# Mixture lists: lines dealt to VectorE and ScalarE in alternating groups, with half the normalised rows and most bias products behind them

## What was changed

The 64 lines become one tile of memory, in 16 quads of four. ScalarE makes quads 2, 5, 8, 11, 14 and 15 (24 lines), VectorE the other ten (40 lines), and TensorE takes the quads in order. ScalarE normalises eight rows of X before its lines and eight after. TensorE makes three of the bias products before the list and four after it, with the last one where it was. The comparison `mine`, which the first tile needs, moves behind the list's index.

```diff
--- before.py
+++ after.py
@@ -2047,7 +2047,7 @@
     mine = room.sb("mine", [P, TILES, E])
     col = room.sb("col", [P, TOP * B, COLS], F32R)
     at_k = tT[:, 2:4].rearrange("p n c q t -> p (n c q t)")[:, 0:TOP * B * E].rearrange("p (k b e) -> p k b e", k=TOP, b=B)
-    lines = [room.sb(f"line{j}", [P, TOP * B // 2, P], F32R) for j in range(2)]
+    lines = room.sb("lines", [P, TOP * B, P], F32R)
     apart = [tT[:, 0].rearrange("p c q t -> p (c q) t"), tT[:, 1].rearrange("p c q t -> p (c q) t")]
     spare = room.sb("spare", [P, COLS])
     index = room.sb("index", [P, COLS], mybir.dt.uint32)
@@ -2113,8 +2113,11 @@
         lo, hi = ENDS[n]
         return range(lo, lo + 1), range(lo + 1, hi)
 
-    def bk(k, b):
-        return k * B + b
+    QUADS = TOP * B // 4
+    BY_SCALAR = (2, 5, 8, 11, 14, 15)
+    BY_VECTOR = [n for n in range(QUADS) if n not in BY_SCALAR]
+    FIRST_ROWS = B // 2
+    FIRST_B2 = 3
 
     with nc.Block() as block:
 
@@ -2206,23 +2209,27 @@
             for n in range(4):
                 act.wait_ge(g_turned, n + 1)
                 nc.scalar.copy(gT[:, n], g_ps[n % 2][0:E]).then_inc(g_copied, 1)
-            for b in range(B):
-                row = X[:, b * D:(b + 1) * D]
-                nc.scalar.activation(row, row, ACT.Identity, scale=rstd[:, b:b + 1],
-                                     bias=offset[:, b:b + 1]).then_inc(x_normed, 1)
+            def norm_rows(some):
+                for b in some:
+                    row = X[:, b * D:(b + 1) * D]
+                    nc.scalar.activation(row, row, ACT.Identity, scale=rstd[:, b:b + 1],
+                                         bias=offset[:, b:b + 1]).then_inc(x_normed, 1)
+
+            norm_rows(range(FIRST_ROWS))
             act.wait_ge(low_ready, 1)
-            for n in range(TOP * B // 8):
+            for n, quad in enumerate(BY_SCALAR):
                 reached(act, line_act_ready, n - 1)
-                at = TOP * B // 2 + 4 * n
                 for q in range(4):
-                    m = nc.scalar.activation(apart[n % 2][:, q], iota, ACT.Square, scale=-1.0, bias=low[:, at + q:at + q + 1])
+                    at = 4 * quad + q
+                    m = nc.scalar.activation(apart[n % 2][:, q], iota, ACT.Square, scale=-1.0, bias=low[:, at:at + 1])
                 m.then_inc(square_ready, 1)
                 act.wait_ge(square_ready, n + 1)
                 for q in range(4):
-                    b = (at + q) % B
-                    m = nc.scalar.activation(lines[1][:, 4 * n + q], apart[n % 2][:, q], ACT.Relu,
-                                             scale=minus_ids[:, b:b + 1], bias=ids[:, b:b + 1])
+                    at = 4 * quad + q
+                    m = nc.scalar.activation(lines[:, at], apart[n % 2][:, q], ACT.Relu,
+                                             scale=minus_ids[:, at % B:at % B + 1], bias=ids[:, at % B:at % B + 1])
                 m.then_inc(line_act_ready, 1)
+            norm_rows(range(FIRST_ROWS, B))
 
             def copy_xT(i):
                 act.wait_ge(x_turned, i + 1)
@@ -2290,21 +2297,22 @@
                                          b2[:], start=True, stop=True)
                 m.then_inc(b2_made, 1)
 
-            for n in range(PAIRS - 1):
-                if n == 4:
-                    pe.wait_ge(slot_ready, 1)
-                    pe.wait_ge(g_copied, 4)
+            for n in range(FIRST_B2):
                 add_b2(n)
-            for k in range(TOP):
-                for b in range(0, B, 4):
-                    pe.wait_ge(col_ready, bk(k, b) // 4 + 1)
-                    if k < 2:
-                        pe.wait_ge(line_ready, bk(k, b) // 4 + 1)
-                    else:
-                        pe.wait_ge(line_act_ready, bk(k - 2, b) // 4 + 1)
-                    for at in range(bk(k, b), bk(k, b) + 4):
-                        m = nc.tensor.matmul(list_ps, lines[k // 2][:, at - k // 2 * 2 * B], col[:, at], start=(at == 0), stop=(at == TOP * B - 1))
+            for quad in range(QUADS):
+                pe.wait_ge(col_ready, quad + 1)
+                if quad in BY_SCALAR:
+                    pe.wait_ge(line_act_ready, BY_SCALAR.index(quad) + 1)
+                else:
+                    pe.wait_ge(line_ready, BY_VECTOR.index(quad) + 1)
+                for at in range(4 * quad, 4 * quad + 4):
+                    m = nc.tensor.matmul(list_ps, lines[:, at], col[:, at], start=(at == 0), stop=(at == TOP * B - 1))
             m.then_inc(list_made, 1)
+
+            pe.wait_ge(slot_ready, 1)
+            pe.wait_ge(g_copied, 4)
+            for n in range(FIRST_B2, PAIRS - 1):
+                add_b2(n)
 
             def turn(i):
                 pe.wait_ge(x_loaded[i % RX], 16 * HT * (i // RX + 1))
@@ -2428,24 +2436,22 @@
                 dve.wait_ge(high_ready, 1)
                 nc.vector.scalar_tensor_tensor(low[:], high[:], -float(P), place[:], ALU.mult, ALU.add).then_inc(low_ready, 1)
                 dve.wait_ge(low_ready, 1)
-                for k in range(TOP):
-                    for b in range(0, B, 4):
-                        at = bk(k, b)
-                        nc.vector.tensor_tensor(col[:, at:at + 4], iota[:, None, 0:COLS].to_broadcast([P, 4, COLS]),
-                                                high[:, at:at + 4, None].to_broadcast([P, 4, COLS]),
-                                                ALU.is_equal).then_inc(col_ready, 1)
-                        if k < 2:
-                            for n in range(b, b + 4):
-                                at = bk(k, n)
-                                m = nc.vector.tensor_scalar(lines[0][:, at], iota, low[:, at:at + 1], ids[:, n:n + 1],
-                                                            ALU.is_equal, ALU.mult)
-                            m.then_inc(line_ready, 1)
-                nc.vector.tensor_tensor(mine[:], owner[:, :, None].to_broadcast([P, TILES, E]),
-                                        iota[:, None, 0:E].to_broadcast([P, TILES, E]), ALU.is_equal).then_inc(mine_ready, 1)
+                for quad in range(QUADS):
+                    at = 4 * quad
+                    nc.vector.tensor_tensor(col[:, at:at + 4], iota[:, None, 0:COLS].to_broadcast([P, 4, COLS]),
+                                            high[:, at:at + 4, None].to_broadcast([P, 4, COLS]),
+                                            ALU.is_equal).then_inc(col_ready, 1)
+                    if quad in BY_VECTOR:
+                        for at in range(4 * quad, 4 * quad + 4):
+                            m = nc.vector.tensor_scalar(lines[:, at], iota, low[:, at:at + 1], ids[:, at % B:at % B + 1],
+                                                        ALU.is_equal, ALU.mult)
+                        m.then_inc(line_ready, 1)
                 dve.wait_ge(list_made, 1)
                 nc.vector.scalar_tensor_tensor(spare[:], list_ps, 0.0, padrow, ALU.is_equal, ALU.mult).then_inc(spare_ready, 1)
                 dve.wait_ge(spare_ready, 1)
                 nc.vector.scalar_tensor_tensor(index[:], spare[:], -1.0, list_ps, ALU.add, ALU.add).then_inc(index_ready, 1)
+                nc.vector.tensor_tensor(mine[:], owner[:, :, None].to_broadcast([P, TILES, E]),
+                                        iota[:, None, 0:E].to_broadcast([P, TILES, E]), ALU.is_equal).then_inc(mine_ready, 1)
 
             nc.vector.memset(places[:], NEG).then_inc(ready, 1)
             route()
```

## The program it belongs to

```python
t = xf * jax.lax.rsqrt(jnp.mean(xf * xf, axis=-1, keepdims=True) + EPS) * norm_w
logits = t @ gate_w.T + gate_b
vals, idx = jax.lax.top_k(logits, TOP_K)                     # TOP_K = 4, 16 experts
gates_k = jax.nn.softmax(vals, axis=-1)
G = jnp.zeros((M, E), x.dtype).at[jnp.arange(M)[:, None], idx].set(gates_k)
h = jnp.einsum('mh,eoh->emo', t, w1) + b1[:, None, :]
a = jnp.minimum(h[..., ::2], LIMIT)
b = jnp.clip(h[..., 1::2], -LIMIT, LIMIT)
act = a * jax.nn.sigmoid(ALPHA * a) * (b + 1.0)
y = jnp.einsum('emi,edi->emd', act, w2) + b2[:, None, :]
delta = jnp.einsum('me,emd->md', G, y)
return x + delta.reshape(B, S, H)
```

## Where the time went without the edit

| what | value |
|---|---|
| median of 3 runs (lowest to highest) | 1764.78 us (1764.14 to 1769.53) |
| the profiled execution: its own time, its span | 1769.08 us, 1767.3 us |
| busy PE / VectorE / ScalarE / GpSimd, whole span | 82% / 63% / 56% / 44% |
| TensorE's granted clock, 1414 to 1468 us | 0.50 |
| the same, 1468 to 1475 us | 0.63 |
| the same, 1475 to 1700 us | 1.00 |
| 16 up products of a tile (L2336), first tile / third tile | 3.75 us / 1.95 us |
| 4 down products of a tile (L2345), first tile / second tile | 1.12 us / 1.03 us |
| GpSimd busy, 1500 to 1600 us | 78.25 of 100 us |

### Its profile

The page is one execution under the profiler, slowest core; times in us unless marked ns, Lnnn a source line. Parts: engine busy times, 40 slices in busy tenths (PEclk is TensorE's granted clock), DMA queues, the critical chain, the costliest instruction groups (busy, mean ns, idle before and its releaser), DMA issues. The chain is left out here.

```text
span 1767.3 us, 29911 instructions
## 1 busy us (share of the span) xinstructions
PE 1440.9 (82%) x9238; PEld 1130.4 (64%) x9238; DVE 1106.0 (63%) x2779; ACT 990.0 (56%) x2393; POOL 778.3 (44%) x640
## 2 busy tenths in 40 slices
PE   6889999999999369999968999987822468999882
PEld 5778888888887235555546766665622457788771
DVE  4555666666655667777636343445679776777774
ACT  4766666666666247777663343423467484555442
POOL 3545656665665121111000166641255305777773
PEclk9999999999999679999977899997955558999996
DMA  4111000000000253223123288841000077999996
GB/s 131 49 60 37 1 1 1 1 1 1 1 1 1 71 131 84 69 69 84 30 85 105 80 217 232 219 111 48 1 0 1 0 259 220 240 240 239 231 242 164
DMA packets 91039, 166.06 MB, mean 94 GB/s; under 512 B 11840, under 2 KB 64720, under 8 KB 88592
## 3 DMA queue, kind: packets, MB, share of 16 engines
q1 hardware_dynamic: 67808, 132.35, 24.3%
q0 software_dynamic: 22656, 31.76, 9.6%
q10 hardware_dynamic: 432, 0.20, 0.0%
HBM read 125.51 MB, written 38.23 MB: 93 GB/s over the span
## 5 line engine op out<-in xcount | busy, mean ns | idle before, releaser
L302 POOL TENSOR_TENSOR all_ctx<-all_ctx,A_sin 128x512 f32<-128x512 f32 x128 | 165.5, 1293 | 233.4 <-ACT all_ctx L332 233.4
L841 DVE TENSOR_REDUCE B_negmax<-bank 128x2 f32<-128x512 f32 x256 | 164.6, 688 | 51.2 <-PE bank L763 49.0
L690 ACT ACTIVATE B_pr<-bank 128x512 f32<-128x512 f32 x256 | 147.9, 602 | 72.0 <-PE bank L754 69.9
L331 ACT COPY all_ctx<-bank 64x512 f32<-64x512 f32 x128 | 74.8, 585 | 180.2 <-DVE A_qT L495 177.2
L2336 PE MATMUL bank<-F_t,F_w 128*128 128x128 f32 x1264 | 155.8, 277 | 0.4 <-ACT F_t L2231 0.4
L2336 PEld LDWEIGHTS bank<-F_t,F_w 128*128 128x128 f32 x1264 | 149.2, 194 | 0.8 <-issue 0.8
L2174 POOL DMA_INDIRECT acc<-all_ctx,F_index x79 | 126.5, 1602 | 46.5 <-ACT all_ctx L2250 14.3
L763 PE MATMUL bank<-B_KS,B_QS 128*128 128x256 bf16 x512 | 102.2, 284 | 18.9 <-DMA B_QS<-spread 14.3
L185 PE MATMUL bank<-A_xT_hi,A_wqk_hi 128*128 128x512 f32 x256 | 108.4, 423 | 11.2 <-DVE A_wqk_lo L464 11.2
L754 PE MATMUL bank<-B_QS,B_KS 128*128 128x256 bf16 x512 | 99.6, 278 | 14.7 <-DMA B_QS<-B_shift 10.1
L2167 POOL DMA_INDIRECT all_ctx<-rows,F_index x79 | 78.0, 987 | 71.5 <-DVE F_index L2448 47.8
(11 more groups left out here) (416 smaller groups left out, 4219.0 us busy)
## 6 DMA issues: line engine op xcount, KB each, us to landing
F_w<-in_m_wb SPq DMA_DIRECT2D x79, 514.0 KB, 4.7
C_lines<-in_f_wb SPq DMA_DIRECT2D x18, 608.0 KB, 5.4
BC_up<-in_f_wb SPq DMA_DIRECT2D x14, 608.0 KB, 4.5
spread<-B_part SPq DMA_DIRECT2D x16, 384.0 KB, 2.8
c_acc<-C_zero SPq DMA_DIRECT2D x2, 2304.0 KB
BC_down<-in_f_wb SPq DMA_DIRECT2D x7, 608.0 KB, 5.4
all_ctx<-in_wqk SPq DMA_DIRECT2D x16, 256.0 KB, 3.2
F_w_all<-in_m_w SPq DMA_DIRECT2D x1, 4096.0 KB, 13.5
```

Source lines behind the costliest of these rows:

```text
L302: nc.gpsimd.tensor_tensor(to, to, sin[:, None, :].to_broadcast([P, BG, P]), ALU.mult).then_inc(turned[i], 1)
L690: nc.scalar.activation(pr[h % (2 * HB)][:], s_ps[h % 2][:], ACT.Exp).then_inc(p_ready, 1)
L841: nc.vector.tensor_reduce(negmax[:, :, g], m_ps[g % 2][:], AX.X, ALU.max, negate=True).then_inc(max_ready, 1)
```

## Measured

The kernel needs nearly the same time, 0.25% less.

| what | before | after |
|---|---|---|
| median (lowest to highest), 20 runs each | 1769.5 us (1760.9 to 1776.89) | 1765.11 us (1758.39 to 1771.06) |
| ratio to the kernel before, 95% interval | | 0.9975 (0.9964 to 0.9985) |
| span of the profiled execution | 1767.3 us | 1764.1 us |

The change gains 0.25%, that is 0.0025 x 1769.5 = 4.4 us, with an interval of 2.7 to 6.4 us. The kernel is faster, as the interval doesn't reach 1, and by less than 0.3%. The median of 1764.78 us in the table of the kernel before came from three runs; over twenty runs that kernel takes 1769.5 us.

A forecast was written before the change was run, and what follows sets the result against it. The last bias addition was taken to release the first turn and the store of X, with GpSimd setting the pace behind the first scatter: 1764.8 - 5 = 1759.8 us, 8 times in 10 between 1755.5 and 1764.5.

The forecast's parts named there:

- the base of the sum: Time of the whole kernel before the change, taken as 1764.8 us, from which 5 us was subtracted.
- The list's new end: Routing part before the gathers: ScalarE and VectorE finish level, list summed near 1453.0 instead of 1462.3, gathers about 9.5 us earlier.
- The forecast of 5 us at the first turn: TensorE's first gathered rows wait for VectorE's last bias addition: start near 1462.6 instead of 1467.7, about 5 us earlier.
- The store and the first scatter: Store of X after the bias additions, for which the first scatter waited 7.29 us, moves by the same 5 us.
- The way to a slower time: TensorE's clock rises later against the loop; four more tiles at the lower level cost about 7.6 us, time 1767.4; slower 0.10.
- GpSimd's gathers and scatters set the pace behind the first scatter: In the loop after the first scatter, GpSimd sets the pace and the 5 us shift reaches the end.

## Looking back

### Why the gain was forecast and the time was not

**The main cause.** The change brings the token list forward by 9.35 us, but the loop over tiles begins when the last addition of the bias (the product of gates and second bias, in pairs of rows) is done. That comes only 5.13 us earlier, since five pairs of bias products, 8.90 us of TensorE, now stand behind the list. Those 5 us are the gain: the kernel takes 0.9975 of its time before, 4.4 us of 1769.5 us. With all bias pairs put behind the list, and the list as early as in the changed kernel, the first turn fell back to its old place and the kernel took 1.0009 of its time before. With GpSimd's first gather held back by 5.0 us instead, the first turn stayed and the kernel took 0.9974. With four bias pairs left out, the first turn came another 4.77 us earlier and the kernel took 0.9949. With all 16 rows normalised ahead of the lines again, 1.48 us of the 5.13 us was left, and the kernel took 0.9984 (0.9968 to 1.0001).

TensorE's own work is the limit that comes next. From its first bias product to the first turn, before and then after (us of the stretch, then busy time and instructions of PE, PEld, DVE, ACT and POOL, clock, DMA share, GB/s):

```profile
1429.77:1467.69 37.92, 28.95 (x98) 24.34 (x97) 25.55 (x71) 30.97 (x81) 3.65 (x4) 0.50 0.49 171
```

```profile
1430.41:1463.21 32.80, 29.61 (x97) 24.71 (x97) 27.87 (x79) 25.34 (x65) 6.81 (x6) 0.50 0.60 208
```

Its work there is nearly the same, but it was idle for 8.97 us before and for 3.19 us after. With the same work on TensorE ahead of the first turn and the same clock, those 3.19 us are all that a still earlier list could gain at the first turn.

**The step that failed: the base of the sum.** The sum read 1764.8 - 5 = 1759.8 us, with a range up to 1764.5 us, and the measured time is 1765.11 us. The gain in it was right within its interval (5 us forecast, 4.4 us measured, 2.7 to 6.4 us). The base was not: 1764.78 us was the median of only three runs, and twenty runs of the same kernel give 1769.5 us, with single runs from 1760.9 to 1776.89 us; 31 more beside the later experiments give 1768.53 us. The base was off by 4.7 us, as much as the gain itself, and 1769.5 - 5 = 1764.5 us would have been 0.6 us from the measured time. That two of the three runs fell that low was bad luck; to trust them was not. There was a sign of it ahead of the result: the profiled execution, from which every term of the sum was read, took 1769.08 us, and the range left it out.

**The list's new end.** The end of the token list was forecast by adding up instructions: ScalarE with six quads of lines at 2.87 us, VectorE with ten quads and sixteen column groups, level at about 1451.7 us, and gathers about 9.5 us earlier. In the trace ScalarE ends its lines at 1452.04 us, 1451.39 us with the later start of the mixture taken off. VectorE ends its last column groups at 1451.51 us, 1450.86 us with that start taken off, so it was some 0.9 us faster than the sum had it. The first gather is 9.35 us earlier.

**What the loop waits for.** That the first turn follows the last bias addition and not the gather was read from one row of the profile before: TensorE's turn, idle for 2.71 us, released by VectorE's addition. The forecast of 5 us at the first turn came from 1.76 us for each of five bias pairs and one addition of 0.61 us; its terms add up to 1462.4 us and not to the 1462.6 us that it gave. 5.13 us was measured. The runs with all bias pairs behind the list and with the gathers held back show that this reading was right.

**The store and the first scatter.** Here the forecast was a little off: the first scatter, which waits for the store of X, was to move by the same 5 us as the first turn, and moved by 6.24 us. The store of X that it waits for begins with the last addition; until the first scatter it took 1479.00 - 1467.66 = 11.34 us before and 1473.41 - 1463.18 = 10.23 us after. Before, three gathers were issued after the store had begun, and after the change one. With the gathers held back, four were, and it took 1474.57 - 1463.64 = 10.93 us. With all bias pairs behind the list one was, and it took 1477.30 - 1467.16 = 10.14 us. That fits a store slowed by gathers beside it, though four gathers cost less than three, and isn't shown by itself. At the last scatter the shift is 4.28 us, so some 2 us was lost again inside the loop, but the loop's own spread is as large (below), and one trace of each kernel can't tell the two apart.

**The way to a slower time.** The forecast's way to a slower kernel was that TensorE's clock would rise later against the loop, at a price of 7.6 us for four tiles. It rose earlier: near 1467 us after the change, 3.8 us behind the first turn, against near 1473 us and 5.3 us before, and the 16 up products of the first tile took 3.13 us instead of 3.75 us. From the first turn to the second tile's up products it took 4.68 us instead of 5.45 us, and this 0.8 us is not in the sum; whether it reached the end isn't shown. The clock isn't what carries the gain: with four bias pairs left out it rose near 1462.6 us, 4.8 us behind the first turn and so later against the loop than after the change, and that kernel was the fastest.

**What stays open.** The first turn and the store of X hang on the same addition, and no run parted them; which of the two carries the shift to the end isn't shown. The trace speaks for the store. The forecast had GpSimd's gathers and scatters set the pace behind the first scatter, and the timeline of the kernel after fits that:

```profile
1476.64 1.59 POOL L2177 DMA_INDIRECT acc<-all_ctx,F_index  x1 [0.30 <-issue]
1478.53 0.99 POOL L2170 DMA_INDIRECT all_ctx<-rows,F_index  x1 [0.30 <-issue]
1479.83 1.59 POOL L2177 DMA_INDIRECT acc<-all_ctx,F_index  x1 [0.30 <-issue]
...
1497.50 0.44 PE L2322 MATMUL bank<-all_ident,all_ctx 128*128 128x128 f32 x2 [0.60 <-DMA all_ctx<-rows,F_index]
```

GpSimd takes 3.19 us for a tile here, with nothing but 0.30 us between its instructions, and 3.32 us on the mean of the loop; TensorE takes 2.87 us for a tile as long as it has rows, and from 1497.50 us on it waits for gathered rows, 22.9 us of the 200 us from 1500 us. So GpSimd's first scatter, held by the store, is the likelier carrier. The interval of 2.7 to 6.4 us fits the 6.24 us of the first scatter as well as the 5.13 us of the first turn.

### What to carry to other kernels

When two chains meet ahead of a loop, shortening one is worth only the distance to the other: look in the profile for what ended the wait of the loop's first instruction, and move work behind the shortened chain only as far as it doesn't become the longer one. Here the five bias pairs that stand behind the list, four of them moved there by the change, set the gain, and the rest of what the early list gave became a wait. Count also the idle time of the engine that both chains need: TensorE's 8.97 us ahead of the loop was the most that could be gained there without taking work off it. A forecast of a time has two terms, the base and the difference, and a median of three runs of a kernel that spreads by 0.9% is no base for a range of half a per cent; the time of the profiled execution beside it is a second sample that costs nothing.

### What the runs showed beside that

**A gather held by a VectorE instruction.** The first gather took 2.03 us of GpSimd in the changed kernel, against 1.05 us before. The timeline of the kernel after:

```profile
1454.07 1.47 DVE L2453 TENSOR_TENSOR F_mine<-F_owner,all_m_tab 128x1264 f32<-128x1264 f32 x1
1454.43 2.03 POOL L2170 DMA_INDIRECT all_ctx<-rows,F_index  x1 [38.41 <-DVE F_index L2452]
...
1456.77 0.98 POOL L2170 DMA_INDIRECT all_ctx<-rows,F_index  x1 [0.30 <-issue]
```

The comparison that the change moved behind the index runs from 1454.07 to 1455.54 us, and the gather ends 0.92 us after it, about as long as a gather takes. All four kernels in which the two overlap show 2.03 us; the two in which the gather is issued without it show 1.05 us. The Trainium skill, in "SBUF — State Buffer", section "Who interferes with whom", says that a VectorE instruction with two SBUF inputs contends with a GpSimd instruction that reads SBUF. The trace agrees: 2.03 us against 1.05 us; no run moved the comparison alone. After the change it cost nothing, since the loop wasn't waiting for this gather.

**The spread of the unchanged part.** The mixture's first instruction lies between 1411.11 and 1415.33 us in the six traces, though everything ahead of it is the same. From the first turn to the last scatter the loop took 268.67 us before, 269.52 us after, and 272.08 us with all bias pairs behind the list. A difference of spans is therefore no measure of a gain of 4 us; the events counted from a common start, and many runs, are.

**A busy TensorE at the lower clock.** Before the change TensorE was busy for all of 1445 to 1450 us, with list products of 80 columns, at a granted clock of 0.50. After the change bias products over 16 partitions ran for 8.90 us, also at 0.50. In both kernels the clock rose only within the loop, 3.8 to 5.3 us behind the first turn.
